# Order of the attention steps in a decoder layer: three engines and the sync queue issue the same work in another order

## What was changed

Nothing is computed differently, and no instruction is added or taken away; each engine issues a step in a new order.

- TensorE: the values are weighed (`weigh_values`) and the keys, the bias row and the values of the cross attention are made right behind the projection of keys and values; the projection of the queries follows them instead of preceding them.
- VectorE: the context's residual (`add_context`) and the statistics for the third norm come ahead of the low part of the first norm; `shift` is made between the second and the third norm; `invert_sum` comes behind the first residual.
- ScalarE: the copy of the high part of the context goes behind the copy of the turned probabilities, the first norm behind both; the values are copied before the queries' exponential, and the keys' high parts are made before it too.
- Sync queue: the load of the context is issued ahead of the transposing DMAs.

```diff
--- before.py
+++ after.py
@@ -493,15 +493,15 @@
                     sp.dma_start(stage2[:, :, :], w2_shared[1]).then_inc(s["w2_loaded"], 16)
                 if i > 0:
                     load_x(i + 3)
-                if live(i - 4):
-                    turn_third(i - 4)
-                if live(i - 2):
-                    turn_norm(1, i - 2)
                 if live(i - 1):
                     b = i - 1
                     sp.wait_ge(s["ctxT_done"], b)
                     sp.dma_start(ctx_sb[0:CK, :], ctx_in[ds(b, 1)].rearrange("b s d -> s (b d)"))\
                         .then_inc(s["ctx_loaded"], 16)
+                if live(i - 4):
+                    turn_third(i - 4)
+                if live(i - 2):
+                    turn_norm(1, i - 2)
                 if live(i - 3):
                     store_x2(i - 3)
                 if live(i + 1):
@@ -762,19 +762,17 @@
                 if live(i - 1):
                     got(act, "state_done", i - 1)
                     copy(state, bank_st[:, :, 0:D + 1], "state_copied")
-                if live(i - 2):
-                    got(act, "ctxT_done", i - 2)
-                    copy(ctxT16[:, :, 0, :], ctxT_ps, "ctxT_hi")
                 if live(i - 3):
                     exp_scores(i - 3)
                 if live(i - 2):
                     high(1, i - 2)
                 if live(i - 4):
                     high_third(i - 4)
-                if live(i + 1) and i != -1:
-                    norm_first(i + 1)
                 if live(i - 3):
                     copy_prob(i - 3)
+                if live(i - 2):
+                    got(act, "ctxT_done", i - 2)
+                    copy(ctxT16[:, :, 0, :], ctxT_ps, "ctxT_hi")
                 if i == LAST + 1:
                     gelu(0, E)
                     gelu(1, E)
@@ -782,26 +780,36 @@
                     gelu(3, E)
                     gelu(4, E)
                 if live(i + 1) and i != -1:
+                    norm_first(i + 1)
+                if live(i + 1) and i != -1:
                     high(0, i + 1)
                 if live(i):
                     got(act, "kv_done", i)
                     got_if(act, "kfeat_ready", i - 1)
                     act.activation(expk, bank_kv[:, :, 0:D], ACT.Exp, scale=UNSCALE).then_inc(s["expk_ready"], 1)
+                if live(i):
+                    got(act, "kv_done", i)
                     got_if(act, "state_done", i - 1)
+                    got_if(act, "kfeat_ready", i - 1)
                     act.activation(kfeat, bank_kv[:, :, 0:D], ACT.Relu, scale=UNSCALE).then_inc(s["reluk_ready"], 1)
-                    got(act, "q_done", i)
-                    got_if(act, "qfeat_ready", i - 1)
-                    act.activation(expq, qps, ACT.Exp, scale=UNSCALE).then_inc(s["expq_ready"], 1)
+                if live(i):
+                    got(act, "kv_done", i)
+                    got_if(act, "state_done", i - 1)
                     act.activation(vones[:, :, 0:D], bank_kv[:, :, D:2 * D], ACT.Copy, scale=UNSCALE)\
                         .then_inc(s["v_copied"], 1)
-                    got_if(act, "attn_done", i - 1)
-                    act.activation(qfeatT, qps, ACT.Relu, scale=UNSCALE).then_inc(s["reluq_ready"], 1)
                 if live(i - 2):
                     got(act, "k2v2_done", i - 2)
                     for m in range(DK):
                         act.activation(key16[:, m, 0, :], k2T_ps[:, m, :], ACT.Identity, bias=key_bias[:, m:m + 1])
                     act.activation(row16[0:1, 0, :], row_ps[0:1, :], ACT.Identity, bias=row_bias[0:1, :])\
                         .then_inc(s["key_hi"], 1)
+                if live(i):
+                    got(act, "q_done", i)
+                    got_if(act, "qfeat_ready", i - 1)
+                    act.activation(expq, qps, ACT.Exp, scale=UNSCALE).then_inc(s["expq_ready"], 1)
+                if live(i):
+                    got_if(act, "attn_done", i - 1)
+                    act.activation(qfeatT, qps, ACT.Relu, scale=UNSCALE).then_inc(s["reluq_ready"], 1)
                 if i == LAST + 1:
                     gelu(2, E)
                     exp_table()
@@ -1017,9 +1025,14 @@
                     score_max(i - 3)
                 if live(i + 1) or live(i - 2) or live(i - 4):
                     dve.wait_ge(s["rstd_ready"], i + 2)
-                for n, b in ((1, i - 2), (2, i - 4)):
-                    if live(b):
-                        layer_norm(n, b)
+                if live(i - 2):
+                    layer_norm(1, i - 2)
+                if live(i + 1) and i != -1:
+                    got(dve, "hi1_ready", i)
+                    dve.scalar_tensor_tensor(shift[:, :], mv[:, 0, :, 0], -1.0, rstd[:, 0:TB], ALU.mult, ALU.mult)\
+                        .then_inc(s["shift_ready"], 1)
+                if live(i - 4):
+                    layer_norm(2, i - 4)
                 if i == -1:
                     layer_norm(0, 0)
                     low(0, 0)
@@ -1028,9 +1041,6 @@
                         op = dve.scalar_tensor_tensor(proj16[:, k, 1, :], flat_stage[k][:, 0:3 * D], W_SCALE,
                                                       proj16[:, k, 0, :], ALU.mult, ALU.subtract)
                     op.then_inc(s["proj_lo"], 1)
-                elif live(i + 1):
-                    dve.scalar_tensor_tensor(shift[:, :], mv[:, 0, :, 0], -1.0, rstd[:, 0:TB], ALU.mult, ALU.mult)\
-                        .then_inc(s["shift_ready"], 1)
                 if live(i - 1):
                     b = i - 1
                     got(dve, "attn_done", b)
@@ -1041,8 +1051,6 @@
                     low(1, i - 2)
                 if live(i - 4):
                     low_third(i - 4)
-                if live(i - 3):
-                    invert_sum(i - 3)
                 if live(i - 1):
                     b = i - 1
                     dve.wait_ge(s["z_step"], 2 * b + 2)
@@ -1050,7 +1058,10 @@
                         r = rows[:, b * TB + tt, 0:D]
                         op = dve.scalar_tensor_tensor(r, bank_st[:, tt, 0:D], zinv[:, tt:tt + 1], r, ALU.mult, ALU.add)
                     op.then_inc(s["x1_ready"], 1)
-                    sums(i, 1, b, sums_of[-1][0] == 1)
+                if live(i - 3):
+                    invert_sum(i - 3)
+                if live(i - 1):
+                    sums(i, 1, i - 1, sums_of[-1][0] == 1)
                 if live(i - 2):
                     got(dve, "ctxT_hi", i - 2)
                     dve.tensor_tensor(ctxT16[:, :, 1, :], ctxT_ps, ctxT16[:, :, 0, :], ALU.subtract)\
@@ -1059,26 +1070,29 @@
                     split(0)
                 elif i == LAST + 2:
                     split(3)
-                if live(i + 1) and i != -1:
-                    low(0, i + 1)
+                if live(i - 3):
+                    add_context(i - 3)
                 if live(i + 2) and i <= 0:
                     sums(i, 0, i + 2, len(sums_of) == 1)
                 if live(i):
                     got(dve, "reluk_ready", i)
                     dve.scalar_tensor_tensor(kfeat, expk, 1.0, kfeat, ALU.min, ALU.add).then_inc(s["kfeat_ready"], 1)
                 if live(i - 3):
-                    add_context(i - 3)
                     sums(i, 2, i - 3, True)
                 if i == LAST + 1:
                     split(1)
                 elif i == LAST + 2:
                     split(4)
+                if live(i + 1) and i != -1:
+                    low(0, i + 1)
                 if sums_of:
                     variances(i, sums_of)
                 if live(i - 2):
                     got(dve, "key_hi", i - 2)
                     dve.scalar_tensor_tensor(v2[0:CK, :], v2_ps[0:CK, :], 1.0 / W_SCALE, bv[0:CK, :],
                                              ALU.mult, ALU.add).then_inc(s["v2_ready"], 1)
+                if live(i - 2):
+                    got(dve, "key_hi", i - 2)
                     for m in range(DK):
                         dve.scalar_tensor_tensor(key16[:, m, 1, :], k2T_ps[:, m, :], key_bias[:, m:m + 1],
                                                  key16[:, m, 0, :], ALU.add, ALU.subtract)
@@ -1502,20 +1516,6 @@
                                 op = pe.matmul(bank_kv[:, t, :], xnT[0][:, t, a, k, :], proj16[:, k, c, D:3 * D],
                                                start=(k, a, c) == (0, 0, 0), stop=(k, a, c) == (DK - 1, 1, 0))
                     op.then_inc(s["kv_done"], 1)
-                    got_if(pe, "reluq_ready", i - 1)
-                    for m in range(DK):
-                        for k in range(DK):
-                            for a, c in PASSES:
-                                op = pe.matmul(qps[:, m, :].rearrange("p (t n) -> p t n", t=TB),
-                                               proj16[:, k, c, m * P:(m + 1) * P], xnT[0][:, :, a, k, :],
-                                               start=(k, a, c) == (0, 0, 0), stop=(k, a, c) == (DK - 1, 1, 0))
-                    op.then_inc(s["q_done"], 1)
```

(21 more changed lines are left out.)

## The computation

```python
def _L0_attn_ref(x, W):                       # q, k, v from one projection
    q, k, v = jnp.split(x @ W, 3, axis=-1)
    q = jax.nn.elu(q) + 1.0
    k = jax.nn.elu(k) + 1.0
    KV = jnp.einsum('bld,blh->bhd', k, v)
    k_sum = k.sum(axis=1)
    Z = 1.0 / (jnp.einsum('bld,bd->bl', q, k_sum) + EPS)
    return jnp.einsum('bld,bhd,bl->blh', q, KV, Z)

def _L0_xattn_ref(query_input, key_input, value_input, Wq, bq, Wk, bk, Wv, bv):
    q = query_input @ Wq + bq
    k = key_input @ Wk + bk
    v = value_input @ Wv + bv
    attn = jax.nn.softmax(jnp.einsum('bqd,bkd->bqk', q, k) / scale, axis=-1)
    return jnp.einsum('bqk,bkd->bqd', attn, v)

x = x + _L0_attn_ref(_layernorm(x, axis=-1), L0_attn_W)
x = x + _L0_xattn_ref(_layernorm(x, axis=-1), ctx_1024, ctx_1024, ...)
x = x + _L0_ffn_ref(_layernorm(x, axis=-1), ...)   # shared expert + top 2 of 8
```

## Baseline

| what | value |
|---|---|
| time, median of 3 runs | 773.7 us (772.38 to 774.64) |
| the profiled execution: its time, its span | 775.57 us, 773.8 us |
| TensorE matmul busy | 740.7 us (96%) |
| VectorE busy | 593.5 us (77%) |
| ScalarE busy | 413.7 us (53%) |
| chain that ended last, by engine | PE 84%, DMA 6%, DVE 4% |
| mean granted TensorE clock | 0.995 |

### Its profile

The page is one execution under the profiler, slowest core; times in us unless marked ns, Lnnn a source line. Parts: engine busy times, 40 slices in busy tenths (PEclk is TensorE's granted clock), DMA queues, the critical chain, the costliest instruction groups (busy, mean ns, idle before and its releaser), DMA issues.

```text
span 773.8 us, 21960 instructions
## 1 busy us (share of the span) xinstructions
PE 740.7 (96%) x6919; PEld 618.9 (80%) x6919; DVE 593.5 (77%) x1797; ACT 413.7 (53%) x936; POOL 229.2 (30%) x221
## 2 busy tenths in 40 slices
PE   3999999999889999999999999999999999999995
PEld 1677677776668888888888888888888888887883
DVE  4589999997858889899776666776677777777774
ACT  3577667665766666676633333333333334555552
POOL 2110110110110257576203333322333323332333
PEclk9999999999999999999999999999999999999998
DMA  4666897865363179998724434455444434445441
GB/s 146 173 169 163 224 205 184 213 149 77 84 176 94 53 227 324 291 295 286 198 68 71 64 57 64 65 69 70 67 60 63 65 65 71 69 71 79 68 70 22
DMA packets 163123, 97.29 MB, mean 126 GB/s; under 512 B 105260, under 2 KB 158408, under 8 KB 163016
## 3 DMA queue, kind: packets, MB, share of 16 engines
q1 hardware_dynamic: 149720, 78.81, 41.4%
q0 software_dynamic: 13296, 17.09, 12.7%
HBM read 38.73 MB, written 36.15 MB: 97 GB/s over the span
## 4 chain that ended last, share of the span: by engine, by line
PE 84%; DMA 6%; DVE 4%; issue 1%; SPq 1%; ACT 1%; POOL 0%; POOLq 0%; DVEq 0%; ACTq 0%
PE bank_kv L1404 9%; PE bank_kv L1405 9%; PE bank_kv L1406 9%; PE bank_st L1383 5%; PE bank_st L1382 5%; PE bank_st L1381 5%; PE bank L1381 5%; PE bank L1383 5%; PE bank L1382 5%; PE bank_kv L1502 5%; PE bank_kv L1397 4%; PE bank_st L1481 4%; PE bank_st L1462 3%; DMA out<-expert_buffers,token 3%; PE bank L1509 2%; DMA w_parts<-w_parts 2%
## 5 line engine op out<-in xcount | busy, mean ns | idle before, releaser
L748 ACT ACTIVATE expert_buffers<-bank_st,bias_columns 128x256 f32<-128x256 f32 (+1 forms) x248 | 108.1, 437 | 136.5 <-DVE expert_buffers L1009 78.9
L1404 PE MATMUL bank_kv<-w_parts,expert_buffers 128*128 (+1 forms) x656 | 179.2, 273 | 1.7 <-DVE expert_buffers L1009 1.7
L1406 PE MATMUL bank_kv<-w_parts,expert_buffers 128*128 (+1 forms) x656 | 179.1, 273 | 0.0
L1405 PE MATMUL bank_kv<-w_parts,expert_buffers 128*128 (+1 forms) x656 | 179.1, 273 | 0.0
L748 ACT ACTIVATE expert_buffers<-bank,bias_columns 128x256 f32<-128x256 f32 (+1 forms) x246 | 107.2, 436 | 128.2 <-PE bank L1383 97.0
L1009 DVE SCALAR_TENSOR_TENSOR expert_buffers<-expert_buffers 128x256 f16<-128x256 f32 x328 | 138.9, 425 | 22.4 <-ACT expert_buffers L754 10.8
L1008 DVE TENSOR_SCALAR expert_buffers<-expert_buffers 128x256 f16<-128x256 f32 x260 | 82.4, 317 | 63.2 <-ACT expert_buffers L748 55.9
L669 POOL DMA_INDIRECT out<-expert_buffers,token x71 | 117.9, 1660 | 18.3 <-issue 17.8
L1381 PE MATMUL bank<-expert_buffers,w_parts 128*128 128x256 f16 (+1 forms) x368 | 86.9, 248 | 1.4 <-ACT expert_buffers L748 1.4
L623 POOL TENSOR_TENSOR rstd<-var_eps,minus_half 128x6 f32<-128x6 f32 x21 | 28.0, 1331 | 199.9 <-DVE var_eps L996 199.9
L1383 PE MATMUL bank_st<-expert_buffers,w_parts 128*128 128x256 f16 (+1 forms) x368 | 87.0, 248 | 0.0
(11 more groups left out here) (218 smaller groups left out, 1561.4 us busy)
## 6 DMA issues: line engine op xcount, KB each, us to landing
rows_by_expert<-w_parts SPq DMA_DIRECT2D x12, 795.0 KB, 5.2
stage_w<-in_L_ffn_Wfc SPq DMA_DIRECT2D x9, 512.0 KB, 5.3
stage_w<-in_L_ffn_Wproj SPq DMA_DIRECT2D x9, 512.0 KB, 5.6
rows<-in_x SPq DMA_DIRECT2D x16, 256.0 KB, 4.8
x_residual<-rows SPq DMA_DIRECT2D x16, 256.0 KB, 2.5
expert_buffers<-x_residual SPq DMA_DIRECT2D x16, 256.0 KB
out<-expert_buffers SPq DMA_DIRECT2D x16, 256.0 KB, 4.7
w_parts<-in_L_ffn_Wfc SPq DMA_DIRECT2D x7, 512.0 KB, 6.3
```

Of the source, the lines that this page charges most:

```text
L748: act.activation(spare[:, at], hid_of(c)[:, 0:width(G)], ACT.Gelu_apprx_tanh, bias=bias, scale=UNSCALE).then_inc(s["gelu_done"], 1)
L1404: pe.matmul(y, g[:, 0, tile(t)], w_hi, start=f == 0 and t == 0, stop=False, skip_group_check=True)
L1405: pe.matmul(y, g[:, 0, tile(t)], w_lo, start=False, stop=False, skip_group_check=True)
L1406: op = pe.matmul(y, g[:, 1, tile(t)], w_hi, start=False, stop=f == FC - 1, skip_group_check=True)
```

## Timing with the edit

The kernel needs nearly the same time, 0.31% less.

The changed kernel takes 771.45 us (median of 12 runs, 770.59 to 773.34) where the kernel before takes 773.88 us beside it. The ratio is 0.9969, with a 95% interval of 0.9957 to 0.9981: faster by 0.31%, or 2.4 us. The interval reaches to both sides of the bound of 0.3%. One of the 12 executions of the kernel before took 866.24 us, a slow run, and is left out of the ratio. The profiled execution has a span of 771.6 us, and 773.8 us before.

A forecast was written before the change was run, and what follows sets the result against it. TensorE was taken as the limit in full steps, busy 39.81 of 40 us. 0.8 us back there, 0.5 us in late steps, 1 us lost in the first: 0.3 us faster, 773.4 us, range 769.5 to 777.0 us.

The forecast's parts named there:

- 0.8 us back in the full steps: Full attention steps: only TensorE's idle 0.19 us in 40 can return, about 0.06 us a step over some 14 steps.
- 0.5 us in the late ones: Late steps: one waited for a transposing DMA of 5.64 us, whose issue may come 0.2 us earlier; some 0.5 us back.
- 1 us lost in the first: First steps: first norm's low part stands behind work awaiting the projection; next projection up to 1.3 us later, once or twice.
- what a faster outcome needed: Faster beyond 0.3%, chance 0.30: TensorE's modelled busy time must hide waits that the new order takes away.
- VectorE is close behind: Full attention steps: VectorE is busy 37.61 of 40 us, behind TensorE, the limit, at 39.81 us.
- The values are weighed 1.3 us earlier: VectorE, before the context's residual: its 0.19 us wait goes, so everything behind it on VectorE comes 0.2 us earlier.
- the tie at the scores: Scores start at 102.40 us, 0.09 us after VectorE ends the keys' last low part; that part comes 0.2 us earlier.
- The keys' matmuls may wait up to 0.3 us a step: Keys' matmuls want the context's low part at 97.1 to 97.4 us, it ends at 97.43; nil if VectorE runs ahead.

The follow-up runs named there:

- the fastest version: Changed kernel with the router's logits later on TensorE and the second norm's transposing DMA issued ahead of the third norm's: 768.27 us, ratio 0.9938.

## Looking back

### Why the prediction was right, and what it missed

The main cause of the 2.4 us: in the full steps of the kernel before, VectorE's residual of the context waited for the weighed values, which TensorE made only behind the queries' projection; the rest of VectorE's step, its score maximum, ScalarE's exponentials and TensorE's next projection all came later by it. TensorE's and ScalarE's moves together take that wait away and shorten the usual full step by 0.27 of 0.32 us. With the values weighed and the keys made ahead of the queries' projection, and on ScalarE the values' copy and the keys' high parts ahead of the queries' exponential, and nothing else of the change, the kernel took 772.4 us (ratio 0.9973, 0.9958 to 0.9988; 1.4 us by the medians) with usual steps of 11.63 us. The steps of the kernel before are 11.90 us, those of the whole change 11.58 us. By the timeline, the residual then starts 0.60 us behind the start of the instruction ahead of it and not 0.87 us, and in the step compared row by row VectorE's other distances are as before: that is the 0.27 us.

Forecast were 773.4 us and no change within 0.3%; measured were 771.45 us, a ratio of 0.9969, just beyond that bound and inside the range of 769.5 to 777.0 us. The direction was right, and faster beyond the bound had a chance of 0.30; the sum of 0.3 us was much too small. It was made of 0.8 us back in the full steps, 0.5 us in the late ones and 1 us lost in the first. By the starts of the projections it was 2.88 us back, 0.10 us lost in the three steps with a late DMA in either kernel, and 0.38 us lost in the first three, together 2.40 us. The last two terms were off by 0.60 and 0.62 us in opposite directions and cancelled, which is luck. Point by point:

- The claim: In the full steps it can give back only what TensorE idles, 0.06 us a step, 0.8 us in all. This term was mis-sized: 0.32 us a step were given back. It took TensorE for the only limit, where in the long steps TensorE and VectorE waited for each other in turn, and it read TensorE's idle time from the busy time of matmuls, 39.81 of 40 us, and their ends are modelled. A wait of 0.23 us stood in eight steps behind the linear attention, covered by the modelled end of the matmul before; the weight load beside it showed 0.41 us of waiting for ScalarE's exponentials. Three whole steps with the same 300 weight loads took 35.71 us before and 34.75 us in the changed kernel, with matmuls busy 35.40 and 34.75 us. The prediction had said itself what a faster outcome needed, that the modelled busy time hides waits that the new order takes away, and that is what came. The Trainium skill says in Perfetto Trace Analysis, Identifying the Most-Contended Engine, that matmul busy share is a poor measure of how close TensorE is to its limit and that the weight loads' busy time is a better one. The trace agrees as far as it goes: in these three steps the share of the weight loads rose from 72.4% to 75.1%, that of the matmuls from 99% to 100%. The wait itself stood in neither share, but in the row of one weight load.
- The claim: VectorE is close behind. It was more than close: the long steps hung on it as much as on TensorE. With one more instruction of 0.37 us on VectorE in the kernel before, the 11.90 us steps became 12.23 us, and two steps without the splitting of shared weights stayed at 11.67 us. So VectorE had at least 0.37 us of slack in the steps without that 0.67 us instruction and next to none in the others.
- The claim: The values are weighed 1.3 us earlier, so VectorE's wait of 0.19 us goes, and all behind it comes 0.2 us earlier, the tie at the scores included. Right, and this is the mechanism; but the sum gave it no more than TensorE's 0.06 us. The wait cost 0.27 us a step, since without it the residual also starts 0.08 us before the end of the instruction ahead of it. At the scores, where the keys were now ready 0.5 us ahead, 0.12 us of it showed, and 0.23 us behind the linear attention. But VectorE's own new order is worth little: with the old one put back in the changed kernel the steps were 11.63 us, 0.05 us more. Its wait even became 0.31 us a step in the changed kernel, and cost nothing.
- The claim: The keys' matmuls may wait up to 0.3 us a step for the context's low part. The wait was at most 0.06 us: from the weighing to the keys it is 0.86 to 0.92 us, before 0.86 to 0.87 us. The place is now a tight one. With the extra VectorE instruction in the changed kernel the keys came 0.17 us later behind the projection, and the steps were 11.71 to 11.77 us.
- The claim: The first steps lose up to 1.3 us, once or twice. They lost less. The distances of the first projections are 11.47, 12.17 and 10.55 us before, 11.61, 12.17 and 10.79 us changed: 0.38 us in all. The next distance, 11.67 us before and 11.18 us changed, gave back 0.49 us.
- The claim: A late step gets back some 0.2 to 0.5 us of a wait for a DMA. Mis-sized and one-sided. The late wait of 1.27 us went away whole, but in two other steps the router's logits now waited for the transposing DMA of the third norm, and these steps took 12.55 and 12.34 us, 0.97 and 0.76 us more than a usual one, so that the late steps gave nothing in all. With the logits moved behind the next linear attention both went, and the kernel took 769.36 us (ratio 0.9949).
- The coupling was not priced at all. It treated the orders as gains and losses of one engine each. TensorE's new order alone made the kernel 19 us slower (793.2 us, steps of 13.36 us), since ScalarE then waited 2.88 us a step for the queries' projection before it copied the values and made the keys. With VectorE's new order in addition it was 792.53 us. With the values' copy moved up but not the keys it was 786.74 us. VectorE's order alone made it 782.64 us, since it then waited 1.5 us a step for the weighed values.

What stays open: how much VectorE's order and the sync queue's are worth in time. With either put back the intervals (0.9979 to 1.0002 and 0.9968 to 0.999) overlap that of the whole change, and by the steps it is 0.05 us and nothing. What holds the changed kernel's step at 11.58 us is not shown: VectorE waits 0.31 us in it, and with the logits moved it is 11.52 to 11.59 us. Moving the score maximum of the kernel before ahead of a 0.73 us instruction gave steps of 11.84 us and no change in time (1.0003, 0.9989 to 1.0018). All step lengths are from one profiled execution of each kernel, so how often a DMA comes late in other executions is open too.

### What to carry to other kernels

In a software pipeline with fixed orders, move a producer and all its readers together: one engine's share of a good reorder cost eight times here what the whole brought (19 and 2.4 us). Read an engine's headroom from start-to-start distances of the same instruction in successive steps, and compare steps that differ by one instruction, rather than from matmul busy time. Where two engines wait for each other in turn, look at what one of them does between the other's result and its own, here a projection that the other engine did not need. Once a step is shortened look for loads that used to land just in time, and put what reads them later.

### What the runs showed of the hardware

- TensorE's granted clock fell to 0.50 (1.2 GHz) for 6 us where the matmuls had been busy only 0.52 of 2 us while they waited for a DMA, and in that execution 1.26 of 1.85 us that had been gained before were lost around it. In the changed kernel it was 0.52 and 0.62 over 4 us at the same place; in the fastest version it was 1.00 there, but 0.90, 0.50 and 0.75 from 204 to 210 us, behind 2 us in which TensorE was busy for 0.42 us. The Trainium skill, TensorE: Matmul & The Clock Gate, What's actually happening, says that the clock is throttled by default and that activity releases it. The trace agrees with the second half: after three stretches of 2 us in which matmuls were busy throughout, the clock was 0.94 in the next. What it is by default no run here shows.
- A DMA transpose of the same tiles took 2.51 us from issue to landing late in the kernel before (at 203.88 us, DMA share 0.08, 0.59 and 0.75 in the stretches of 2 us from 202 to 208 us), and 4.35 us in the changed kernel while the share was about 1.05 (106 to 112 us). So a transfer that was in time by a microsecond in one step was late in the next. That the load on the DMA engines is the reason is an argument from these two places; no run varied it alone.
